# One table for the corrections of both edge directions, the second added by accumulating indirect DMAs

**Profile.** The page is one execution under the profiler, slowest core; times in us unless marked ns, Lnnn a source line. Parts: engine busy times, 40 slices in busy tenths (PEclk is TensorE's granted clock), DMA queues, the critical chain, the costliest instruction groups (busy, mean ns, idle before and its releaser), DMA issues.

```text
span 5765.7 us, 39415 instructions
## 1 busy us (share of the span) xinstructions
PE 1535.2 (27%) x8268; PEld 1280.3 (22%) x8268; DVE 2929.9 (51%) x5410; ACT 931.5 (16%) x1541; POOL 3044.7 (53%) x2683
## 2 busy tenths in 40 slices
PE   1126331400477410023230035512840005520000
PEld 0025231300366300022130034412740003310000
DVE  7761475620366660157471036676258725567355
ACT  0013110100244200001010022211321302222100
POOL 2777677777311377777777721100003777418722
PEclk9999985855677555567685567755555556655555
DMA  3222111000233212221100033442114561000044
GB/s 121 63 82 66 43 30 21 16 16 19 89 135 115 64 35 43 66 41 27 22 15 17 19 110 111 125 131 90 50 52 142 171 179 23 14 3 16 18 139 131
DMA packets 205207, 385.11 MB, mean 67 GB/s; under 512 B 106714, under 2 KB 123235, under 8 KB 205112
## 3 DMA queue, kind: packets, MB, share of 16 engines
q1 hardware_dynamic: 121912, 299.76, 15.4%
q0 software_dynamic: 83200, 84.37, 7.4%
HBM read 220.73 MB, written 171.77 MB: 68 GB/s over the span
## 4 chain that ended last, share of the span: by engine, by line
POOL 47%; issue 17%; DVE 16%; PE 13%; ACT 3%; DMA 3%; DVEq 1%; SPq 0%; ACTq 0%; POOLq 0%
POOL arena L588 27%; POOL corr_dram L617 15%; PE ps L910 10%; DVE arena L1177 9%; POOL agg_dram L632 4%; PE ps L947 2%; DVE small L1186 2%; DMA arena<-gat_table 2%; POOL small L649 1%; DVE pool_b L1177 1%; DVE arena L1514 1%; ACT tr L667 1%; PE ps L1120 1%; DVE scratch L1186 1%; DVE pool_a L1177 0%
## 5 line engine op out<-in xcount | busy, mean ns | idle before, releaser
L617 POOL DMA_INDIRECT corr_dram<-arena,out_i x800 | 852.3, 1065 | 259.9 <-issue 259.9
L1177 DVE TENSOR_TENSOR arena<-arena 128x40 f32<-128x40 f32 (+6 forms) x541 | 314.3, 600 | 1271.4 <-DMA arena<-corr_dram 622.9
L649 POOL TENSOR_TENSOR small<-small,power 128x20 f32<-128x20 f32 x60 | 211.6, 3526 | 982.5 <-DVEq L1171 982.5
L667 ACT ACTIVATE tr<-ps 128x256 f32<-128x256 f32 (+1 forms) x960 | 414.7, 441 | 1905.6 <-PE ps L947 1805.7
L588 POOL DMA_INDIRECT arena<-point_dram,src_i x200 | 232.2, 1161 | 652.5 <-DMA point_dram<-pool_b 591.8
L588 POOL DMA_INDIRECT arena<-pair_dram,pair_i x400 | 454.5, 1136 | 152.9 <-issue 127.4
L632 POOL DMA_INDIRECT agg_dram<-arena,out_i x200 | 242.8, 1214 | 250.9 <-DVEq L1171 187.6
L947 PE MATMUL ps<-ident,arena 128*128 128x128 f32 x1200 | 292.8, 356 | 254.9 <-DVEq L1171 254.9
L1177 DVE TENSOR_TENSOR pool_b<-pool_b 128x128 f32<-128x128 f32 (+1 forms) x1275 | 317.6, 291 | 22.2
L910 PE MATMUL ps<-bias_parts,ones_bf 128*128 128x512 bf16 (+1 forms) x240 | 77.7, 448 | 913.3 <-DMA arena<-gat_table 524.0
L1186 DVE TENSOR_REDUCE small<-arena 128x20 f32<-128x1280 f32 (+1 forms) x140 | 208.1, 1486 | 149.4 <-ACT arena L760 106.2
(11 more groups left out here) (270 smaller groups left out, 4690.9 us busy)
## 6 DMA issues: line engine op xcount, KB each, us to landing
arena<-corr_dram SPq DMA_DIRECT2D x80, 640.0 KB, 6.4
corr_dram<-pool_a SPq DMA_DIRECT2D x40, 640.0 KB, 8.5
arena<-in_x SPq DMA_DIRECT2D x40, 560.0 KB
pair_dram<-arena SPq DMA_DIRECT2D x20, 820.0 KB, 3.5
gat_table<-arena SPq DMA_DIRECT2D x20, 800.0 KB, 5.4
corr_dram<-arena,out_i POOLq DMA_INDIRECT x800, 2.2
arena<-gat_table SPq DMA_DIRECT2D x40, 320.0 KB
h_dram<-arena SPq DMA_DIRECT2D x20, 640.0 KB, 5.4
```

Source lines behind the costliest of these rows:

```text
L617: gp.indirect_dma_start(corr_dram[d], bass.IndirectOffsetOnAxis(ap=out_i[d][0:P, t:t + 1], axis=0), G[d][:, t, 0:D], None, bounds_check=li ...
L649: GP.tensor_tensor(small[0:P, 4 + s, :], small[0:P, 2 + s, :], power[0:P, 1:2].broadcast_to([P, CN]), ALU.pow).then_inc(ph["rstd"], 1)
L667: return A.activation(dst, src, ACT.Copy)
L1177: link(V.tensor_tensor(o, x, y, op), w)
```

**Timings so far.**

| | before |
|---|---|
| median time | 5762.65 us (5757.75 to 5767.54) |
| profiled execution | 5767.78 us, span 5765.7 us |
| GpSimd busy | 3044.7 us (53%), 2683 instructions |
| VectorE busy | 2929.9 us (51%), 5410 instructions |
| TensorE busy | 1535.2 us (27%) |
| ScalarE busy | 931.5 us (16%) |
| software DMA queue | 83200 packets, 84.37 MB, 7.4% of 16 engines |
| hardware DMA queue | 121912 packets, 299.76 MB, 15.4% |
| chain that ended last | GpSimd 47%, issue 17%, VectorE 16%, TensorE 13%, ScalarE 3%, DMA 3% |

**Task.**

```python
rels = [(cat([src, loop]), cat([dst, loop]), cat([pos, ones])), (cat([dst, loop]), cat([src, loop]), cat([pos, ones])),
        (cat([src, loop]), cat([dst, loop]), cat([neg, ones])), (cat([dst, loop]), cat([src, loop]), cat([neg, ones]))]
h = x
for l in range(L):
    feats = [_gat(h, gat_W[l, r], ..., rels[r][0], rels[r][1], rels[r][2]) for r in range(R)]
    comb = concatenate([h] + feats, axis=1)
    z = tanh(comb @ mlp_W1[l] + mlp_b1[l]) @ mlp_W2[l] + mlp_b2[l]
    z = z + h
    h = (z - mean(z)) / sqrt(var(z) + EPS) * ln_g[l] + ln_b[l]
# _gat: out = segment_sum(alpha[:, :, None] * h[s], d, num_segments=N)
```

**Modification.** There is one table for the corrections with NP = 51,200 rows and, behind them, EP = 25,600 spare rows. Direction 0 is scattered into it as before. Direction 1 is scattered with an accumulating indirect DMA once direction 0 has landed, and edges that aren't the last of their key go to a spare row of their own, by a minimum with a number laid down at the start. The node stage loads one correction and has one addition less. The table is zeroed at the start and again between the layers; the spare rows once.

```diff
-        corr_dram = [dram(f"corr_dram{d}", (NP, D)) for d in range(2)]
+        corr_all = dram("corr_dram", (NP + EP, D))
+        corr_dram = corr_all[0:NP, :]
...
+        NZERO = [16 * (NCHUNK + EP // P // CN), 16 * (2 * NCHUNK + EP // P // CN)]
...
+        def sp_zero_spare(sp):
+
+            spare = corr_all[NP:NP + EP, :].rearrange("(p t) w -> p (t w)", p=P)
+            with sp.Fori(0, EP // P // CN) as c:
+                sp.dma_start(spare[:, bass.ds(c * (CN * D), CN * D)], zeros[0:P, :]).then_inc(s_zeroed, 16)
...
-                    for d, to in enumerate((n_f, n_r)):
-                        sp.dma_start(flat(to[s]), chunk(corr_dram[d], c, D, CN)).then_inc(ph["corr"][s], 16)
+                    sp.dma_start(flat(n_f[s]), chunk(corr_dram, c, D, CN)).then_inc(ph["corr"][s], 16)
...
-            sp_zeros(sp, corr_dram[0])
+            sp_zeros(sp)
             sp_sorted(sp, 2, 2)
-            sp_zeros(sp, corr_dram[1])
+            sp_zero_spare(sp)
             sp_sorted(sp, 3, 3)
             sp_pairs(sp, 0)
             sp_node(sp, 0)
+            sp_zeros(sp)
...
+            GP.iota(out_i[1][:, :], pattern=[[P, TE]], base=NP, channel_multiplier=1).then_inc(s_const, 1)
...
-            if l == 0:
-                gp.wait_ge(s_zeroed, 16 * 2 * NCHUNK)
-            for t in range(TE):
-                gp.indirect_dma_start(corr_dram[d], bass.IndirectOffsetOnAxis(ap=out_i[d][0:P, t:t + 1], axis=0),
-                                      G[d][:, t, 0:D], None, bounds_check=limit, oob_is_err=False).then_inc(ph["scattered"], 16)
+            if d == 0:
+                gp.wait_ge(s_zeroed, NZERO[l])
+                for t in range(TE):
+                    gp.indirect_dma_start(corr_all, bass.IndirectOffsetOnAxis(ap=out_i[d][0:P, t:t + 1], axis=0),
+                                          G[d][:, t, 0:D], None, bounds_check=limit, oob_is_err=False).then_inc(ph["scattered"], 16)
+            else:
+                gp.wait_ge(ATT[l][0]["scattered"], ATT[l][0].upto("scattered", 16 * TE))
+                for t in range(TE):
+                    gp.indirect_dma_start(corr_all, bass.IndirectOffsetOnAxis(ap=out_i[d][0:P, t:t + 1], axis=0),
+                                          G[d][:, t, 0:D], None, bounds_check=limit_all, oob_is_err=True,
+                                          compute_op=ALU.add).then_inc(ph["scattered"], 16)
...
+                if o:
+                    copy(posbit, out_i[o][0:P, :])
+                    tt(place, place, posbit, ALU.min)
                 copy(out_i[o][0:P, :], place, False)
...
-                        wait(ph["corr"][s], ph.upto("corr", it * 32 + 32))
-                        tt(n_f[s], n_f[s], n_r[s], ALU.add)
+                        wait(ph["corr"][s], ph.upto("corr", it * 16 + 16))
```

More of the change, by code:

```diff
@@ L305, in build @@
                          zc=NCHUNK, sq=NCHUNK, var=NCHUNK, rstd=NCHUNK, h=NCHUNK, rows=NCHUNK,
-                         corr=16 * NCHUNK, hin=16 * NCHUNK, store=16 * NCHUNK // 2))
+                         corr=16 * NCHUNK // 2, hin=16 * NCHUNK, store=16 * NCHUNK // 2))
         HYP = sems("hyp", ("act_asked", "act", "root", "used", "r0", "sq", "x0", "y", "point", "tr", "trc", "mm"), ("load", "store", "store2"))
@@ L313, in build @@
         block = ctx.enter_context(nc.Block())
-        NCONST = 11
+        NCONST = 12
         SCORES_AT = GRP // 2 * P + P % 2
@@ L406, in sp_load_inputs, with sp_zeros @@
                 sp.dma_start(dst, src).then_inc(s_w, 16)
-        def sp_zeros(sp, t):
+        def sp_zeros(sp):
             sp.wait_ge(s_const, NCONST)
             with sp.Fori(0, NCHUNK) as c:
-                sp.dma_start(chunk(t, c, D, CN), zeros[0:P, :]).then_inc(s_zeroed, 16)
+                sp.dma_start(chunk(corr_dram, c, D, CN), zeros[0:P, :]).then_inc(s_zeroed, 16)
+        def sp_zero_spare(sp):
+            spare = corr_all[NP:NP + EP, :].rearrange("(p t) w -> p (t w)", p=P)
+            with sp.Fori(0, EP // P // CN) as c:
+                sp.dma_start(spare[:, bass.ds(c * (CN * D), CN * D)], zeros[0:P, :]).then_inc(s_zeroed, 16)
         def sp_sorted(sp, k, nth):
@@ L608, in pool_edges, with pool_corr @@
                 pool_gather(gp, G[1][:, t, :], pair_dram, pair_i[0:P, t:t + 1], limit_e, s_permuted)
-        def pool_corr(gp, l, d, limit):
+        def pool_corr(gp, l, d, limit, limit_all):
             ph = ATT[l][d]
             gp.wait_ge(ph["carried"], ph.upto("carried", 1))
-            if l == 0:
-                gp.wait_ge(s_zeroed, 16 * 2 * NCHUNK)
-            for t in range(TE):
-                gp.indirect_dma_start(corr_dram[d], bass.IndirectOffsetOnAxis(ap=out_i[d][0:P, t:t + 1], axis=0),
-                                      G[d][:, t, 0:D], None, bounds_check=limit, oob_is_err=False).then_inc(ph["scattered"], 16)
+            if d == 0:
[9 more added lines that the diff above has]
+                                          compute_op=ALU.add).then_inc(ph["scattered"], 16)
         def pool_hyp(gp, limit):
@@ L656, in _ @@
             pool_constants(gp)
-            limit_x, limit, limit_e = gp.to_reg(LAST), gp.to_reg(NP - 1), gp.to_reg(EP - 1)
+            limit_x, limit, limit_e, limit_all = gp.to_reg(LAST), gp.to_reg(NP - 1), gp.to_reg(EP - 1), gp.to_reg(NP + EP - 1)
             for l in range(L):
@@ L660, in _ @@
                 for d in range(2):
-                    pool_corr(gp, l, d, limit)
+                    pool_corr(gp, l, d, limit, limit_all)
                 pool_node(gp, l)
@@ L895, in _ @@
                 if l + 1 == L:
-                    act.wait_ge(s_zeroed, 16 * 2 * NCHUNK)
+                    act.wait_ge(s_zeroed, NZERO[0])
                     act_fn(act, HYP, 0, bias_sc[0:P, 1:2], bias_sc[0:P, 5:6], ACT.Sqrt)
```

**Outcome.** The edit cost 4.1% of the run time.

| | before | after |
|---|---|---|
| median time | 5762.65 us | 6001.59 us (5998.7 to 6004.48) |
| ratio to before | | 1.0414, 95% interval 1.0393 to 1.0435 |
| profiled span | 5765.7 us | 6002.8 us |
| GpSimd busy | 3044.7 us | 3268.1 us |
| VectorE busy | 2929.9 us | 2869.2 us |

The kernel is 4% slower, about 239 us. (Packets are the pieces in which the profile counts a queue's transfers.) GpSimd's busy time grew by 223 us; VectorE's fell by 61 us and nothing came of it.

What follows compares the result with a forecast made beforehand. The prediction took GpSimd's back-to-back scatters, bound by descriptors, to set the time around the change. Its terms summed as 5763 - 15 (loads of h) + 4 (waits) + 20 (accumulating issue) = 5772 us, range 5720 to 5970.

Steps and rivals of the forecast that it cites:

- GpSimd's scatters set the time around the change: Before each layer's node stage: 200 back-to-back scatters on GpSimd, about 1.31 us each, while no other engine works.
- An accumulating scatter: On the exposed path: each of 400 accumulating scatters takes 0.05 us longer to issue than a plain one, +20 us.
- The rival: Direction 1's scatters: second source descriptor per accumulated row, 0.5 us on each of 400, +200 us, about 5960 us; slower: 0.33.
- the prediction's own other terms: Over the whole kernel: 15 us saved by faster loads of h, 4 us lost to the waits between directions.
- bound by descriptors and not by bytes: Scatters ahead of the node stage: DMA engines only 7% busy, so descriptors bound them, not bytes.
- The 40 removed additions: VectorE in the node stages: 40 additions of 1.49 us go (60 us), hardly any of it on the path.
- the load of h by 0.5 us a chunk: Node stages: h may land 0.5 us sooner in each of 20 second-layer chunks, 10 us, some 5 us more in the first.
- One wait of 2 us a layer between the directions: Between the two directions' scatters: one added wait costs 2 us in each layer, +4 us in the sum.
- zeroing for nothing: New zeroing, 20 stores, lies under 400 gathers (525 us if each takes as long as a scatter), costing about nothing.

**Why the prediction was wrong.**

Main cause of the outcome: the accumulating form of the indirect DMA keeps GpSimd busy for 1.555 us an instruction where the plain form takes 0.983 us, and there are 400 of them in the two stretches where GpSimd is the only engine at work. In the changed kernel with nothing but the accumulation taken away, 5759.5 us came back against 6001.6 us; in the kernel before with nothing but the accumulation put in, the time was 6004.9 us.

1. GpSimd's scatters set the time around the change. Right. From the moment direction 1's rows are ready until the node stage starts no other compute engine worked, about 265 us in each layer before and 385 us after.

2. An accumulating scatter was taken to need 0.05 us more than a plain one, 20 us over 400 of them. This is the step that failed, by a factor of twelve: it measured 0.572 us more on GpSimd and about 0.025 us more between instructions, 239 us over the 400. No row priced it. The figure of 0.05 us was set on the likeliest case with nothing behind it, and with 400 serial copies on the path that one term was worth more than all the others together.

3. The rival was 0.5 us more an instruction through a second source descriptor for each row, about 5960 us. Its size was nearly right, 42 us short (the prediction's own other terms plus 200 us give 5952 us); its mechanism is only partly borne out. There are indeed more packets, 144 an instruction against 32, one for each row and 16. But the time isn't in proportion to them: in kernels with 64 rows to an accumulating instruction there are 80 packets and with 32 rows 48, while the instruction still takes 1403 and 1306 ns, against 911 ns for a plain one with 64 rows. Most of the extra, 492 of 572 ns, stays when half the rows go. In the Trainium skill, Collectives: The Full Stack, under The bandwidth ceiling, the reduce step of a collective emits two source descriptors per chunk, one for each operand that the add has to read. The packets of this case grow with the rows, which agrees in direction; no view here shows source descriptors by themselves.

4. The scatters were said to be bound by descriptors and not by bytes. Bytes were rightly put aside: with a quarter of the bytes in each accumulated row the instruction stayed at 1554 ns. Nor did a backlog build up. The time from issue until the data had landed was 3.2 us at the median and at most 3.9 us over all 400, with the DMA engines 32% busy. DMA: Bandwidth & Descriptors in the Trainium skill, under SWDGE vs HWDGE vs iDMA, says that software on GpSimd computes the descriptors of such transfers. The measurements agree in this much: it was GpSimd's busy time that grew, by 223 us. What GpSimd does in that time no view here shows.

5. The 40 removed additions were said to lie off the path. Right, and the waits show where the 30 us of layer 1 went. In one chunk of layer 1 before, the addition started at 3584.68 us, while the chain went through matmuls and ScalarE's copies from 3584.20 to 3591.90 us. VectorE's waits by what ended them (us, times, longest), over the node stage of layer 1; first the kernel before, then after. L1177 and L1192 are one helper's line in the two kernels, L910 and L925 are the matmuls:

```profile
DVE arena L1177 <- DMA arena<-corr_dram: 313.4, 1, 313.4
DVE arena L1177 <- PE ps L910: 105.3, 21, 9.1
...
DVE arena L1177 <- DVE small L1180: 9.2, 18, 0.9
```

```profile
DVE arena L1192 <- PE ps L925: 581.2, 21, 445.9
```

The longest waits belong to the start of the stage: 313.4 us for the table and then 9.1 us for the first matmuls before, 445.9 us for both after. Without them VectorE waited 105.3 - 9.1 = 96.2 us for TensorE before and 581.2 - 445.9 = 135.3 us after, 39 us more, while 9.2 us of waits on its own instruction L1180, ahead of the additions, went away. That leaves 30 us more of waiting, as much as the 20 additions of 1.49 us that are gone. It now waits in the time in which it used to add.

6. Half of the correction loads gone were to speed the load of h by 0.5 us a chunk, 10 us in layer 1 and 5 us in layer 0. Wrong in its mechanism. The first load of h in layer 1's node stage in the kernel before, then four pieces of the same chain after (start us, us, what):

```profile
3352.97 8.42 DMA arena<-gat_table
```

```profile
3587.99 6.17 DMA arena<-gat_table
...
3768.54 5.03 DMA arena<-gat_table
...
3812.84 4.93 DMA arena<-gat_table
...
3901.61 4.71 DMA arena<-gat_table
```

Past the first, the loads of h on the chain took 4.84 us on the mean before and 4.88 us after, so they gained nothing on the mean. The first landed sooner after its start, by 2.2 us in layer 1 and by 1.7 us in layer 0 (7.47 to 5.74 us). From its first load of h to the next stage's first load, layer 1's node stage went from 460.5 to 459.2 us, and from its first load of h to its last store layer 0's went from 470.1 to 465.6 us: 6 us saved instead of 15. Net of what it costs, the whole change without the accumulation was worth 4 us, ratio 0.9992 (0.9982 to 1.0001).

7. One wait of 2 us a layer between the directions, and zeroing for nothing. Right: the wait was 4.2 us over both layers, and from the last store of layer 0's node stage to the last store of pairs ahead of layer 1's gather from them, the stretch over which the new zeroing runs, it is 2610.19 - 2078.65 = 531.5 us with the new zeroing, 2494.18 - 1961.17 = 533.0 us before. DMA: Bandwidth & Descriptors, under Rules for kernel authors, in the Trainium skill has an accumulating DMA read its destination first and write it later with nothing held in between, and asks for a wait on the earlier DMA's semaphore; no run here dropped the wait.

**What to carry to other kernels.**

When a change swaps the form of an instruction that stands hundreds of times in a row on the critical engine, price that instruction first: count times difference is the whole answer, and here 400 x 0.6 us outweighed 40 loads and 40 additions that were hidden already. Here an add done in the DMA cost the engine that issues it 0.6 us, and the adds taken from a waiting VectorE gave nothing back. Where no trace has the new form, let the rival's price widen the range and the chances in proportion to the count, and don't write a small number because the DMA engines look idle: here it was the issuing engine that paid.

**What the runs showed of the hardware.**

- An indirect DMA with addition took GpSimd 1555 ns for 128 rows, 1403 ns for 64 and 1306 ns for 32; the plain one took 983 ns for 128 and 911 ns for 64 (with VectorE idle; beside a working VectorE single plain ones took up to 5.7 us). Fewer rows to an instruction was a bad trade in either form: half the rows saved 7% of the plain instruction and 10% of the accumulating one.
- The width of a row didn't matter to GpSimd: 64 and 16 floats took 1555 and 1554 ns.
- Skipping rows by the bound spared nothing. With direction 1's skipped rows skipped by the bound or written to spare rows (about 29 of 128 in each instruction, an estimate from the 2.93 MB between the two kernels) there were 128000 packets either way and 6004.9 against 6001.6 us; the median instruction was 1555 ns in both, and in the plain form 982 and 983 ns.
- In the accumulating form the packets went from 32 an instruction to one for each row and 16 more (144, 80 and 48 for 128, 64 and 32 rows); the data landed 3.2 instead of 2.2 us after the issue, and the DMA engines were 32% instead of 7% busy. What GpSimd does in the part of the extra that doesn't shrink with the rows stays open.
